# Mixture stage of an attention and mixture kernel: bf16 one-hot matmuls for the slot tables, shares added later, experts packed in registers, memory rows by lane

### What is the reference?

```python
x = x + ao @ wo
h = _rmsnorm(x, ln2_w)
logits = h @ router_w
probs = jax.nn.softmax(logits, axis=-1)
topv, topi = jax.lax.top_k(probs, 2)
topv = topv / jnp.sum(topv, axis=-1, keepdims=True)
weights = jnp.sum(jax.nn.one_hot(topi, 8) * topv[..., None], axis=-2)
gate = jnp.einsum('bsd,edm->bsem', h, w_gate)      # m = 448
up = jnp.einsum('bsd,edm->bsem', h, w_up)
act = jax.nn.silu(gate) * up * weights[..., None]
return x + jnp.einsum('bsem,emd->bsd', act, w_down)
```

### What was edited?

The one-hot operands and the count matmuls' operands become bf16; the constants for them are cast by ScalarE at the head of its program. The row number is split into two columns, the share into three bf16 parts; the share matmuls stand behind tile 0's gate and up matmuls. The experts' numbers come packed, eight to a word, in three words. Memory rows are numbered lane first, and a token's two result rows lie side by side.

```diff
+        k.slots_b = sb("slots_b", [P, 3 * P], BF16)
+        earlier, ones, lanes = (k.slots_b[:, n * P:(n + 1) * P] for n in range(3))
-            return dram_rows.rearrange("(t p) d -> p t d", p=P)
+            return dram_rows.rearrange("(p t) d -> p t d", p=P)
 # sync engine
-                for j in range(CHOICES):
-                    sp.dma_start(y_in[:, j, 4 * c:4 * c + 4, :], tiles_in(y_rows[j * TOK:(j + 1) * TOK, :])[:, 4 * c:4 * c + 4, :])\
-                        .then_inc(y_back[c], 16)
+                sp.dma_start(y_in[:, 4 * c:4 * c + 4, :, :], y_rows[0:CHOICES * TOK, :]
+                             .rearrange("(p t j) d -> p t j d", p=P, j=CHOICES)[:, 4 * c:4 * c + 4, :, :]).then_inc(y_back[c], 16)
 # TensorE
-            pe.matmul(queue_bank, slot_const(k, "earlier"), chosen[:, :, :], start=True, stop=False)
+            pe.matmul(queue_bank, earlier, chosen[:, :, :], start=True, stop=False)
-                last = pe.matmul(row_bank, in_lane[:, n, :], row_in[:, n, :], start=n == 0, stop=n == ROWS - 1)
+                last = pe.matmul(row_bank, in_lane[:, n, :], row_in[:, n, :, :], start=n == 0, stop=n == ROWS - 1)
-            pe.wait_ge(route_dve, SHARE_DVE)
-            for n in range(ROWS):
-                last = pe.matmul(share_bank, in_lane[:, n, :], share_in[:, n, :], start=n == 0, stop=n == ROWS - 1)
-            last.then_inc(route_ps, 1)
             pe.wait_ge(route_dve, EXPERT_DVE)
-            experts = [pe.value_load(expert[0:1, i:i + 1], min_val=0, max_val=E - 1) for i in range(SLOT_TILES)]
+            packs = [pe.value_load(packed[0:1, i:i + 1], min_val=0, max_val=E ** PACK - 1) for i in range(PACKS)]
+            experts = [(packs[i // PACK] >> (3 * (i % PACK))) & (E - 1) for i in range(SLOT_TILES)]
+            def shares():
+                pe.wait_ge(route_dve, SHARE_DVE)
+                for n in range(ROWS):
+                    last = pe.matmul(share_bank, in_lane[:, n, :], share_in[:, n, :, :], start=n == 0, stop=n == ROWS - 1)
+                last.then_inc(route_ps, 1)
...
             for i in range(SLOT_TILES + 2):
                 if i < SLOT_TILES:
                     gate_up(i)
+                if i == 0:
+                    shares()
 # ScalarE, head of the stage
+            act.wait_ge(slots_in, 16)
+            act.activation(k.slots_b[:, :], k.slots[:, 0:3 * P], ACT.Copy).then_inc(route_act, 1)
             for i in range(2):
                 act.wait_ge(route_ps, AOT_PS + i)
                 act.activation(aoT[:, i * BANK:(i + 1) * BANK], aoT_bank[i][:, :], ACT.Copy).then_inc(route_act, 1)
...
-            act.wait_ge(route_ps, SHARE_PS)
-            act.activation(slot_share[:, :], share_bank, ACT.Copy).then_inc(route_act, 1)
 # GpSimd, behind share[:, 1, :]
+            for a in range(PARTS):
+                pool.tensor_scalar(share_part[:, a, :], whole if a == 0 else share_rest[:, :], 1.0, 1.0, ALU.mult, ALU.mult)
+                if a + 1 < PARTS:
+                    pool.tensor_tensor(share_rest[:, :], whole if a == 0 else share_rest[:, :], share_part[:, a, :], ALU.subtract)
 # VectorE
-            dve.tensor_tensor(row_in[:, :, :], in_tile[:, :, :], row_at[:, :].unsqueeze(2).broadcast_to([P, ROWS, SLOT_TILES]), ALU.mult)
+            dve.tensor_tensor(row_in[:, :, 0, :], in_tile[:, :, :], slot_const(k, "turns").unsqueeze(2).broadcast_to([P, ROWS, SLOT_TILES]), ALU.mult)
+            dve.tensor_scalar(row_in[:, :, 1, :], in_tile[:, :, :], slot_const(k, "row"), None, ALU.mult).then_inc(route_dve, 1)
+            dve.wait_ge(route_act, CAST_ACT)
-                dve.tensor_tensor(in_lane[:, n:n + 4, :], slot_const(k, "lanes").unsqueeze(1).broadcast_to([P, 4, P]),
-                                  lane[:, n:n + 4].unsqueeze(2).broadcast_to([P, 4, P]), ALU.is_equal).then_inc(route_dve, 1)
+                dve.tensor_tensor(in_lane[:, n:n + 4, :], lanes.unsqueeze(1).broadcast_to([P, 4, P]),
+                                  lane_b[:, n:n + 4].unsqueeze(2).broadcast_to([P, 4, P]), ALU.is_equal).then_inc(route_dve, 1)
             dve.wait_ge(route_ps, ROW_PS)
-            link(dve.tensor_scalar(y_at[:, :], row_bank, slot_const(k, "spare"), None, ALU.add))
-            dve.tensor_scalar(h_at[:, :], y_at[:, :], TOK - 1, None, ALU.bitwise_and).then_inc(route_dve, 1)
+            link(dve.tensor_scalar(unfilled[:, :], row_bank[:, 0, :], 0.0, slot_const(k, "spare"), ALU.is_equal, ALU.mult))
+            link(dve.scalar_tensor_tensor(row_of[:, :], row_bank[:, 1, :], float(CHOICES * TT), unfilled[:, :], ALU.mult, ALU.add))
+            link(dve.scalar_tensor_tensor(y_at[:, :], row_bank[:, 0, :], -1.0, row_of[:, :], ALU.add, ALU.add))
+            dve.tensor_scalar(h_at[:, :], y_at[:, :], 1, TOK - 1, ALU.logical_shift_right, ALU.bitwise_and).then_inc(route_dve, 1)
...
+            def slot_shares():
+                dve.wait_ge(route_ps, SHARE_PS)
+                dve.tensor_reduce(slot_share[:, :], share_bank.rearrange("p a i -> p i a"), AX_X, ALU.add).then_inc(route_dve, 1)
```

More of the change, by code:

```diff
@@ L1737, in _ @@
                 output_copy(s - 1)
-SLOT_CONSTS = {"earlier": P, "ones": P, "lanes": P, "filled": E, "lower": E * E, "tiles": SLOT_TILES, "starts": SLOT_TILES, "spare": 1,
-               "rows": CHOICES * TT}
+PACK = 8
+PACKS = -(-SLOT_TILES // PACK)
+SLOT_CONSTS = {"earlier": P, "ones": P, "lanes": P, "filled": E, "lower": E * E, "tiles": PACKS * PACK, "digits": PACKS * PACK,
+               "starts": SLOT_TILES, "spare": 1, "row": 1, "turns": CHOICES * TT}
 def slot_const(k, name):
@@ L1783, in mixture @@
         RING = 4
-        TURNS = 3
+        TURNS, PARTS = 3, 3
         h_rows = nc.dram_tensor("h_rows", (TOK, D), F32).ap()
@@ L1794, in mixture @@
         pick, picked = sb("pick", [P, CHOICES, TT, E]), sb("picked", [P, CHOICES, TT, E])
-        chosen, queue = sb("chosen", [P, TT + 1, E]), sb("queue", [P, TT, E])
+        chosen, queue = sb("chosen", [P, TT + 1, E], BF16), sb("queue", [P, TT, E])
         more, before, n_tiles, start = sb("more", [P, E, E]), sb("before", [P, E, E]), sb("n_tiles", [P, E]), sb("start", [P, E])
         slot, lane = (sb(n, [P, CHOICES * TT], I32) for n in ("slot", "lane"))
-        tile_at, row_at = (sb(n, [P, CHOICES * TT]) for n in ("tile_at", "row_at"))
-        in_tile, row_in, share_in = (sb(n, [P, CHOICES * TT, SLOT_TILES]) for n in ("in_tile", "row_in", "share_in"))
-        in_lane = sb("in_lane", [P, CHOICES * TT, P])
+        tile_at, lane_b = sb("tile_at", [P, CHOICES * TT]), sb("lane_b", [P, CHOICES * TT], BF16)
+        in_tile = sb("in_tile", [P, CHOICES * TT, SLOT_TILES], BF16)
+        row_in, share_in = (sb(n, [P, CHOICES * TT, w, SLOT_TILES], BF16) for n, w in (("row_in", 2), ("share_in", PARTS)))
+        in_lane = sb("in_lane", [P, CHOICES * TT, P], BF16)
+        share_rest, share_part = sb("share_rest", [P, CHOICES * TT]), sb("share_part", [P, PARTS, CHOICES * TT], BF16)
+        unfilled, row_of = sb("unfilled", [P, SLOT_TILES]), sb("row_of", [P, SLOT_TILES])
         y_at, h_at = sb("y_at", [P, SLOT_TILES], U32), sb("h_at", [P, SLOT_TILES], U32)
         slot_share = sb("slot_share", [P, SLOT_TILES])
-        passed, expert_f, expert = sb("passed", [P, SLOT_TILES, E - 1]), sb("expert_f", [P, SLOT_TILES]), sb("expert", [P, SLOT_TILES], I32)
+        passed, packed_f, packed = sb("passed", [P, PACKS * PACK, E - 1]), sb("packed_f", [P, PACKS]), sb("packed", [P, PACKS], I32)
         h_row, y_row = sb("h_row", [P, RING, D]), sb("y_row", [P, RING, D])
@@ L1808, in mixture @@
         warm = sb("warm", [P, 1])
-        y_in, total, res = sb("y_in", [P, CHOICES, TT, D]), sb("total6", [P, TT, D]), sb("res", [P, TT, D])
+        y_in, total, res = sb("y_in", [P, TT, CHOICES, D]), sb("total6", [P, TT, D]), sb("res", [P, TT, D])
         banks = [bank(f"mix_bank{i}") for i in range(8)]
@@ L1814, in mixture @@
         queue_bank = banks[7][:, 0:(TT + 1) * E].rearrange("p (t e) -> p t e", e=E)
-        row_bank, share_bank = banks[0][:, 0:SLOT_TILES], banks[1][:, 0:SLOT_TILES]
+        row_bank = banks[0][:, 0:2 * SLOT_TILES].rearrange("p (a i) -> p a i", a=2)
+        share_bank = banks[0][:, BANK // 2:BANK // 2 + PARTS * SLOT_TILES].rearrange("p (a i) -> p a i", a=PARTS)
         y_bank, hT_bank, g_bank, u_bank, aT_bank = banks[0], banks[1], banks[2:4], banks[4:6], banks[6:8]
@@ L1820, in mixture @@
         AOT_PS, ATT_PS, H2T_PS, LOGIT_PS, QUEUE_PS, ROW_PS, SHARE_PS = 1, 3, 5, 7, 8, 9, 10
-        AOT_ACT, SQ_ACT, H2T_ACT, ODDS_ACT, SHARE_ACT = 1, 3, 5, 7, 8
-        X2_DVE, H2_DVE, TOP_DVE, CHOSEN_DVE, ROW_DVE, LANE_DVE, H_AT_DVE, SHARE_DVE, EXPERT_DVE = 1, 3, 5, 6, 7, 8, 12, 13, 14
-        MEAN_POOL, RRMS_POOL, BASE_POOL, BEHIND_POOL, ODDS_POOL, INVERSE_POOL, SHARE_POOL = 1, 2, 5, 6, 7, 8, 9
+        CAST_ACT, AOT_ACT, SQ_ACT, H2T_ACT, ODDS_ACT = 1, 2, 4, 6, 8
+        X2_DVE, H2_DVE, TOP_DVE, CHOSEN_DVE, ROW_DVE, LANE_DVE, H_AT_DVE, EXPERT_DVE, SHARE_DVE, WEIGHT_DVE = 1, 3, 5, 6, 7, 8, 12, 13, 14, 15
```

(77 more changed lines are left out.)

### What did one profiled run look like?

One profiled execution on the slowest core, in us unless ns is written; L12 is line 12 of the kernel. 1 busy time (PEld: TensorE's weight loads), 2 busy tenths in 40 slices (PEclk: granted clock), 3 DMA queues, 4 the chain that ended last, 5 costly groups with the idle time before them and its releaser, 6 DMA issues. The chain is left out here.

```text
span 631.8 us, 11030 instructions
## 1 busy us (share of the span) xinstructions
PE 518.7 (82%) x3275; PEld 407.3 (64%) x3275; DVE 431.9 (68%) x967; ACT 373.0 (59%) x968; POOL 372.3 (59%) x661
## 2 busy tenths in 40 slices
PE   5899899999899898999988647998986463999920
PEld 4567678777677676787766535665554463899920
DVE  5748877886888687978589526998984440577621
ACT  4548767877667766777677416898883200444400
POOL 1527966776777775787676556366965401565431
PEclk9789999999999999999999866999998555899975
DMA  8200010000100000000000011002220100011103
GB/s 298 66 1 1 2 34 2 1 2 2 35 0 2 2 1 1 1 2 2 2 0 2 2 49 47 2 1 89 88 89 18 33 0 18 29 48 39 35 21 108
DMA packets 17018, 18.49 MB, mean 29 GB/s; under 512 B 3041, under 2 KB 14305, under 8 KB 16961
## 3 DMA queue, kind: packets, MB, share of 16 engines
q1 hardware_dynamic: 15024, 14.71, 7.5%
q0 software_dynamic: 1472, 3.02, 1.5%
q10 hardware_dynamic: 464, 0.07, 0.1%
HBM read 15.23 MB, written 2.56 MB: 28 GB/s over the span
## 5 line engine op out<-in xcount | busy, mean ns | idle before, releaser
L1168 POOL TENSOR_SCALAR attn_probs<-attn_probs,rinv 128x512 f32<-128x512 f32 x128 | 90.4, 719 | 20.4 <-DVE rinv L1025 20.3
L860 ACT ACTIVATE attn_probs<-bank,bias 128x512 f32<-128x512 f32 x128 | 87.3, 687 | 13.6 <-DVE bias L1018 13.6
L1034 DVE TENSOR_TENSOR pT_lo<-bank,pT_hi 128x512 fp32r<-128x512 f32 x128 | 86.8, 680 | 7.4 <-ACT pT_hi L878 5.8
L690 PE MATMUL bank<-ident,attn_probs 128*128 128x128 f32 x512 | 78.4, 282 | 14.0 <-POOL attn_probs L1168 11.3
L1010 DVE TENSOR_REDUCE neg_max<-bank 128x1 f32<-128x512 f32 x128 | 83.9, 676 | 4.0 <-PE bank L673 4.0
L690 PEld LDWEIGHTS bank<-ident,attn_probs 128*128 128x128 f32 x512 | 56.3, 142 | 41.3 <-POOL attn_probs L1168 26.0
L878 ACT ACTIVATE pT_hi<-bank 128x512 fp32r<-128x512 f32 x128 | 74.2, 595 | 8.9 <-PE bank L690 8.0
L722 PE MATMUL bank<-pT_hi,vals 128*128 128x256 f32 x256 | 66.3, 291 | 2.2 <-DVE pT_lo L1034 1.4
L722 PE MATMUL bank<-pT_lo,vals 128*128 128x256 f32 x256 | 64.2, 283 | 0.0
L722 PEld LDWEIGHTS bank<-pT_hi,vals 128*128 128x128 f32 x256 | 48.8, 191 | 4.8 <-DVE pT_lo L1034 2.0
L1161 POOL TENSOR_TENSOR total<-row_sum,e 128x2 f32<-128x2 f32 x64 | 15.0, 234 | 62.3 <-ACT e L867 59.4
(11 more groups left out here) (312 smaller groups left out, 1490.0 us busy)
## 6 DMA issues: line engine op xcount, KB each, us to landing
ctx_raw<-in_ctx_T SPq DMA_DIRECT2D x4, 512.0 KB, 3.5
gu_raw<-in_L_ffn_w_gate SPq DMA_DIRECT2D x4, 448.0 KB, 3.5
gu_raw<-in_L_ffn_w_up SPq DMA_DIRECT2D x4, 448.0 KB, 4.3
wkv_raw<-in_L_xattn_Wkv SPq DMA_DIRECT2D x3, 512.0 KB, 8.9
dn_raw<-in_L_ffn_w_down SPq DMA_DIRECT2D x8, 192.0 KB, 4.2
y_in<-y_rows SPq DMA_DIRECT2D x4, 256.0 KB, 3.7
wkv_raw<-in_L_xattn_Wkv SPq DMA_DIRECT2D x2, 256.0 KB, 6.0
wq_raw<-in_L_xattn_Wq SPq DMA_DIRECT2D x1, 512.0 KB, 6.2
```

The costliest lines, as they stand in the source:

```text
L690: last = pe.transpose(t_bank[half][:, j * N + t * P:j * N + (t + 1) * P], probs[:, g % 2, i, t, kt * P:(kt + 1) * P], k.ident[:, :])
L860: act.activation(probs[:, g % 2, i, t, :], score_bank(G, i)[:, :], ACT.Exp, bias=bias[:, t, h:h + 1], scale=X_SCALE, accum_out=row_sum[:, ...
L1034: dve.tensor_tensor(pT_lo[:, i, 2 * half:2 * half + 2, :], t_bank[half][:, :].rearrange("p (j n) -> p j n", j=2), f(pT_hi[:, i, 2 * half:2 ...
L1168: pool.tensor_scalar(probs[:, g % 2, i, t, :], probs[:, g % 2, i, t, :], rinv[:, t, h:h + 1], 1.0, ALU.mult, ALU.mult).then_inc(p_norm_s, 1)
```

### How fast was the old version?

| what | us |
|---|---|
| median time | 635.01 |
| the profiled execution's own time | 633.75 |
| its span | 631.8 |
| mixture's first transpose starts | 483.7 |
| last matmul of the share table ends | 526.3 |
| first scatter issued | 548.04 |
| last of 23 scatters issued, and landed | 619.41, 621.64 |
| tail from there to the span's end | 10.2 |

### Faster or slower?

Run time went down by 2.9%.

| | before | after |
|---|---|---|
| median, us | 635.01 (4 runs, 633.67 to 635.85) | 616.36 (4 runs, 614.15 to 617.67) |
| ratio | | 0.9705, 95% interval 0.9666 to 0.9743 |
| span of the profiled execution | 631.8 | 615.7 |
| mixture's first transpose starts | 483.68 | 487.09 |
| tile 0's first transpose, counted from there | 54.0 | 35.2 |

The kernel became 18.65 us faster; 14.5 us were forecast. In this pair of traces the mixture is 19.5 us shorter and starts 3.4 us later. The stages ahead of it have the same code, so the later start is no effect of the change that these runs can show: over all traces of this study it lies between 483.6 and 487.1 us. The lengths of the mixture are therefore compared from its own first transpose.

What follows compares the result with a forecast made beforehand. The mixture was taken as bound by its serial scatters, so the first one's issue counts: 19.5 - 3.3 - 2.3 = about 14 us sooner, plus 0.5 to 1 us in the read back, 635.0 - 14.5 = 620.5 us, range 616 to 626.

Steps and rivals of the forecast that it cites:

- the gain on the table: Mixture, ahead of tile 0: the table would be ready 6.5 us sooner.
- The scatters bound the kernel from the first one on: Mixture: each scatter waits for the one before; 23 take 73.6 us, 3.2 us each, with TensorE keeping ahead.
- Counts 2.7 us sooner: Count matmuls ahead of tile 0: their 4 us become about 1.3 us in bf16, 2.7 us saved.
- Row table 5 us sooner, hidden behind the compares: Row matmuls: 32 records in 6.99 us become 16 in bf16, ending some 0.5 us behind the in_lane compares; 5 us saved.
- The added VectorE work: Ahead of tile 0: the second row_in product and two more address operations cost about 1 us.
- The wait for the constants costs 3.3 us: Head of the mixture: ScalarE copies aoT near 487.7 instead of 484.34, 3.3 us lost for everything behind it.
- 46 shifts and masks ahead of tile 0, 3 to 4 us: TensorE's queue ahead of tile 0: unpacking the experts' numbers costs 3 to 4 us, beside 2 us for three loads.
- share matmuls cost 2 to 2.5 us behind tile 0's gate: Share matmuls, 7 us, leave the path ahead of tile 0 and cost 2 to 2.5 us behind its gate.
- Read back with two issues, 0.5 to 1 us: Read back after the scatters: two issues instead of four save 0.5 to 1 us.
- The rival, unpacking at each of a tile's 14 dynamic matmuls: TensorE's sequencer needs 4.0 us a tile, over the scatter's 3.2; 23 tiles lose 18 us, 639 us; slower: 0.04.

### Why the forecast had the direction and range, and a gain that was too small

The cause, outright: the time is set by when the first scatter goes out, and two parts brought that forward, each by 11 to 12 us in the traces. Twenty of 23 serial register reads left the way to tile 0: with them put back the kernel took 626.75 us against 616.36, and packing alone in the kernel before took 623.99 against 635.01. And bf16 shortened the one-hot and count matmuls: with float32 in its place the first scatter came 11.4 us later in the trace (12.1 counted from the first count matmul), and the kernel took 631.92 us. By these medians bf16 is the larger part, 15.6 us against 10.4 to 11.0; which is larger stays open. Against both stands ScalarE's wait for the constants, which the change put at the head of the stage: with the cast moved behind the later copies the kernel took 611.47 us.

The measured 616.36 us lies 0.36 us inside the lower end of the forecast's range, 616 to 626: the direction and the path were right, but the gain on the table was put too small and two costs too high, all three to the same side, so that the range held only just.

The forecast's steps, each measured from the two traces:

- The scatters bound the kernel from the first one on. Right: 73.6 us from the first scatter to the read back before, 73.4 after. The first scatter moved by 18.5 us of the mixture's 19.5.
- Counts 2.7 us sooner. Measured 3.5: from the chosen table's end to the next step of VectorE 4.16 us before, 0.66 after. TensorE's eight bf16 matmuls took 0.45 us where 16 float32 records took 3.52.
- Row table 5 us sooner, hidden behind the compares. Measured 4.9: from the first compare to the first address operation 7.86 us before, 2.93 after. The added VectorE work was put at 1 us and cost 0.65.
- The wait for the constants costs 3.3 us. Right in mechanism, somewhat small in size: 4.4 us between the two traces at aoT's copy, 4.2 from the router's logits on. With the cast moved the first scatter came 3.6 us sooner and the time fell by 4.9, in which 1.0 us of shorter scatters has no cause shown. The DMA took 4.7 us to land where 3.6 had been read from the trace before, for 272.5 KB instead of 259.5; it took 3.1 to 4.9 us in the traces of this study, so one landing time was too thin a base.
- **The failed term: 46 shifts and masks ahead of tile 0, 3 to 4 us.** They are not there. The program asks for 23 unpacked values, but TensorE's instructions have only three reads before tile 0, and the shift and mask of a tile stand in that tile, in the time that scatters bound: 43 register operations of 36 ns over 23 tiles. The 0.36 us between two loads, from which the term was sized, is the two further steps of the load itself (146 and 18 ns) and gaps, not the price of a shift. Loads end at 522.0, the gather lands at about the same time, and from the table's end to tile 0 it takes 3.7 us where it took 18.9. That is 15.2 us saved where the forecast had 13.
- **The other: share matmuls cost 2 to 2.5 us behind tile 0's gate.** They took 0.89 us, and the first scatter goes out 10.6 us after tile 0's start instead of 10.3. In the other two traces that have them ahead of tile 0 it took 10.9 (in bf16) and 11.2 (packing alone), so 0.3 us lies within what traces differ by, and nothing like 2 us shows. The rows show what stands against their own length. They end where the clock has risen, and tile 1's gate and up matmuls run behind them at full clock, at 0.36 us and not 0.57 as the first of them in the kernel before. The windows view of the kernel before and, under it, after (the granted clock is the column after POOL busy):

```profile
537.70:542.90 5.20, 4.40 (x13) 3.65 (x14) 1.46 (x4) 1.37 (x4) 2.62 (x3) 0.50 0.08 25
542.90:548.00 5.10, 5.10 (x34) 4.64 (x33) 3.38 (x7) 2.81 (x7) 2.10 (x3) 0.99 0.09 26
```

```profile
522.00:527.00 5.00, 3.90 (x26) 2.99 (x26) 0.58 (x2) 1.10 (x3) 3.79 (x4) 0.54 0.18 52
527.00:533.00 6.00, 6.00 (x41) 5.45 (x39) 4.52 (x10) 3.35 (x8) 2.90 (x4) 1.00 0.14 44
```

- Read back with two issues, 0.5 to 1 us: the tail went from 10.2 to 9.4 us. The row order was not undone by itself, so its part is read from the traces alone: 9.3 to 9.5 us in the five traces with two issues, 10.2 and 10.6 in the two with four. Two issues take 0.79 us of the queue where four took 2.01.
- The rival, unpacking at each of a tile's 14 dynamic matmuls, does not happen: one or two register operations a tile were added (89 instead of 46 on the line of the gate and up matmuls), and the scatters kept their pace, 3.2 us each.

In sum, counted from the mixture's first transpose: the table is 7.8 us sooner by itself and tile 0 another 15.2, against 4.2 for the constants, which makes 18.8 at tile 0. Less 0.3 behind tile 0's gate, and with 0.2 from the scatters and 0.8 from the tail, that is 19.5 us. The forecast had 6.5, 13, -3.3, -2.3, nothing for the scatters and 0.5 to 1.

The parts also add up from the experiments: 11.1 (packing) + 12.1 (bf16, packing in place) - 4.6 (cast) + 0.8 (tail) = 19.4 of 19.5 us. That it comes so close is partly luck, as stretches of the same code differ by up to 1 us between these traces.

### What carries over to other kernels?

An "issue" wait ahead of a stage's first matmul can be the sequencer's own work: look for the register reads of the queue and count them, before counting matmuls. Price a chain of small steps from what the compiled instructions do, since arithmetic on a register may be moved out of the way to where it is free. And a cast or a constant that is needed late should stand late in its engine's program: at the head it made everything behind it wait for a DMA that nothing needed yet; with the cast moved the kernel took 611.47 us instead of 616.36.

### What did the runs show of the hardware?

A register read from SBUF by TensorE's sequencer takes 301 ns, with the two steps that follow it 0.66 us from one to the next, and it does not overlap with the next one, in 23 reads of the kernel before as in those of the kernel that read them one by one again. The Trainium skill, "DMA: Bandwidth & Descriptors", section "Latency and other measured facts", gives about 600 ns as the floor of a tensor_load; the spacing agrees with it, the 301 ns of the record alone do not.

The 16 one-hot matmuls of the row table took 7.03 us in float32 and 1.31 us in bf16 (four packets of 0.31 to 0.34), more than five times less, both at a granted clock of 0.50. A 128x128 weight load takes 333 ns in float32 and 116 ns in bf16, and float32 has two records for each matmul, 32 instead of 16. The views of the row matmuls' line, with float32 put back and then in the changed kernel:

```profile
L1896 PEld LDWEIGHTS mix_bank<-row_in,in_lane x32: 286/333/333, 516.6 to 523.2; 128*128 128x128 f32 x32
```

```profile
L1896 PEld LDWEIGHTS mix_bank<-row_in,in_lane x16: 102/116/118, 515.6 to 517.4; 128*128 128x128 bf16 x16
```

The Trainium skill, "TensorE: Matmul & The Clock Gate", section "Weight-path perf modes", says that weights of 128 columns that aren't float32 are loaded in a faster way, about twice as fast as measured there; the trace agrees in direction, with 2.9 for one record.

VectorE gained nothing from bf16 here: the is_equal that makes 128x512 of in_lane takes 683 ns in both types. Its second operand is broadcast along the innermost dimension in both; whether that is the reason was not tried.
